# Cross-attention over 1601 keys on one core: side units in other steps, and the set-up in another order

## The chip, the cores and the metric

One Trainium2 chip, one of its cores. The metric is the device time of one execution in microseconds (us), as a median of several runs. The core has a matrix engine (TensorE, PE in the rows; its weight loads are PEld), a vector engine (VectorE, DVE), a scalar engine (ScalarE, ACT), a general engine (GpSimd, POOL) and a queue that issues transfers (SyncE, SP). Each runs its own instructions in order and they meet only in semaphores: an instruction that waits holds up everything that stands behind it on its engine.

## The reference

Eight batches, 256 queries of 256 numbers each, 1601 keys of 256 numbers, 16 heads of 16. Cut to what is computed:

```python
a = layer_norm(audio_kv, gamma, beta)              # (8, 1601, 256)
Q, K, V = heads(hidden @ Wq.T), heads(a @ Wk.T), heads(a @ Wv.T)
scores = einsum('bhtd,bhsd->bhts', Q, K) * 16 ** -0.5
attn = softmax(where(mask, scores, -inf))
out = einsum('bhts,bhsd->bhtd', attn, V).reshape(B, T, D) @ Wo.T
return hidden + tanh(gate) * out
```

All in float32. Audio, weights, K and Q are split into a high part, rounded to what TensorE takes at speed, and the remainder (the low part).

## The kernel before

The keys lie in 13 chunks of 128, the heads in four quads of four. The work of a batch is a body of 52 steps, one for each quad and chunk. In a step TensorE writes two halves of scores (`score`, L576), ScalarE takes their exponentials (L760), and every second step TensorE multiplies the probabilities of two steps by V (`mix`, L616). Between the halves stand the searches: `find` (L596) recomputes scores of a quad that is 18 steps ahead into one of three PSUM banks (`found`), and VectorE takes the maximum of the bank (L791), 32 searches a quad. From these maxima VectorE makes the negated row maximum in three bf16 parts by a chain of small operations (`split_max`, L794). After the last chunk of a quad VectorE copies the mixed sums to SBUF (`mixed_sb`, L952); this is in steps 14, 26, 40 and 0 of the following body.

Everything else is in **side units**, listed by hand in `SIDES` (L84): a step, and the units behind its scores and mixes. TensorE computes a unit in `unit` (L504) into a bank of `sides`; ScalarE (`take`, L692) or VectorE (`take`, L825) empties it. `XT` transposes the normalised audio (XT0 to XT6), `QT` and `QP` make Q, `K0` to `K7` make K in two halves of four pieces, `V0` to `V12` make V, `M` turns the three parts of the maximum into rows of Q, `O` transposes `mixed_sb` and VectorE divides it by the sums into `attn`, `A` transposes `attn`, `F` is the output projection. There are two banks, in turn by the unit's place in the list: a unit waits until the bank's last user, two units earlier, was taken (`free_side`, L487). Most units work for the next batch (`batch_ahead`, L92: 1), those that end in "-" for the one before.

A body runs for b = -1 to 8. In the body of b = -1, the **set-up**, there are no scores, so the two score banks serve as side banks too and the units stand in the order of `FIRST_UNITS` (L102): QT0, QP0 and QP1 in step 0, the rest in their steps. Searches of batch 0 begin in step 34. VectorE first runs `first_normalisation` (L895): statistics of 13 chunks, a power on GpSimd, four small operations (`refine`, L880), 13 normalisations (L351). The weights' low parts (`split_weights`, L817) come in step 12. GpSimd meanwhile fills the K rows with ones (`ones_of_k`, L980), four memsets of which one is done at the start and three behind the power.

SP's queue in a body (L431): K rows of the last quad, text and audio of the batch two ahead (`load_audio`, L351, which waits for XT6 of the batch one ahead), then `load_q` (a store of Q to DRAM, a wait for its landing, loads into Q rows), K rows of quad 0 (`load_k`, L410, 14 transfers each, which waits for K0 to K3 to be taken), output, residual, K rows of quads 1 and 2. The searches of a quad wait for its K rows; K4 may overwrite `k_parts` on ScalarE only when the K rows of quads 0 and 1 have landed (L722).

Of the kernel before, what the change touches and what calls it, by code (L numbers as in the profile page):

```python
# [36 lines left out]
B, T, S, D = 8, 256, 1601, 256  # L37
# [7 lines left out]
SC = -(-S // P)  # L45
# [4 lines left out]
STEPS = QUADS * SC  # L50
# [31 lines left out]


SIDES = {  # L84
# [4 lines left out]
}  # L89


# [7 lines left out]
UNITS = [(step, name.strip("-").rstrip("0123456789"), int(name.strip("-").lstrip("XTKVQPOAFM")), batch_ahead(name))  # L99
         for step, names in sorted(SIDES.items()) for name in names.split()]  # L100

FIRST_UNITS = sorted((at for at, u in enumerate(UNITS) if u[3] == 1), key=lambda at: UNITS[at][1] not in ("QT", "QP"))  # L102

PER = {k: sum(u[1] == k for u in UNITS) for k in {u[1] for u in UNITS}}

STATS_FROM = 20
EPS_STEP = STATS_FROM + SC + 1
REFINE_STEP = EPS_STEP + 2
WEIGHTS_STEP = 12

# [42 lines left out]
def xattn_kernel(nc, x, ctx, mask, wq, wk, wv, wo, gamma, beta, gate, out):  # L153
    with ExitStack() as stack:
# [6 lines left out]
        def sem(name):  # L161
            return stack.enter_context(nc.semaphore(name))
# [18 lines left out]
        audio_hi = sb("audio_hi", [P, DC, S_EVEN], F32R)  # L181
# [63 lines left out]
        rstd_ready = sem("rstd_ready")  # L245
        normed = sem("normed")
        audio_high = sem("audio_high")
        v_mask = sem("v_mask")
        audio_in = [sem(f"audio_in{g}") for g in range(AUDIO_DMAS)]
        text_in = sem("text_in")  # L250
# [38 lines left out]
        def side_units(b, k):  # L289

            def step(u):
                return 0 if b == -1 and u[1] in ("QT", "QP") else u[0]

            return [(u[1], u[2], b + u[3], at) for at, u in enumerate(UNITS)
                    if step(u) == k and 0 <= b + u[3] < B]

        def is_first(n, at):

# [32 lines left out]
        def split_audio(engine, index):  # L331

            whole, where = audio_places(index)
            engine.tensor_tensor(audio_lo[where], whole, audio_hi[where].bitcast(F32),  # L334
                                 ALU.subtract).then_inc(audio_low, 1)
# [323 lines left out]
        def _(act):  # L659
# [32 lines left out]
            def take(kind, index, n, at):  # L692
                side = side_bank(at, n)
                if kind == "XT":
# [4 lines left out]
                    if not last_unit:  # L699
                        group, i = divmod(index, DC)  # L700
# [2 lines left out]
                        spans = [(i, P * (SC - 1), SLAST, P * i) for i in range(DC)]  # L703
                    for i, to, width, frm in spans:
                        whole = audio_t[:, index % WHOLE, SLAST * i * last_unit:SLAST * i * last_unit + width]
                        for tile in (whole, audio_hi[:, i, to:to + width])[:2 if n == 0 else 1]:
                            last = nc.scalar.activation(tile, side[:, frm:frm + width], ACT.Identity,  # L707
                                                        bias=beta_c[:, i:i + 1], scale=gamma_c[:, i:i + 1])
                    last.then_inc(taken["XT"], 1)
# [62 lines left out]
        def _(dve):  # L772
# [52 lines left out]
            def take(kind, index, n, at):  # L825
                side = side_bank(at, n)
                if kind == "K":
                    dve.wait_ge(k_high, PER["K"] * n + index + 1)
                    half, piece = divmod(index, PIECES)
                    lo, hi = CUTS[piece], CUTS[piece + 1]  # L830
                    nc.vector.tensor_tensor(k_parts[:, 1, lo:hi], side[:, 0:hi - lo],  # L831
                                            k_parts[:, 0, lo:hi].bitcast(F32), ALU.subtract)\
                        .then_inc(taken["K"], 1)
                elif kind == "QP":
                    dve.wait_ge(q_high, PER["QP"] * n + index + 1)
                    part = slice(T * index, T * (index + 1))
                    nc.vector.scalar_tensor_tensor(q_parts[:, 1, part], side[:, 0:T], SCALE, q_parts[:, 0, part].bitcast(F32),
                                                   ALU.mult, ALU.subtract).then_inc(taken["QP"], 1)
                elif kind == "O":
                    quad = QUADS * n + index  # L840
                    dve.wait_ge(full["O"], quad + 1)
                    sums = side[:, 0:TC * P].rearrange("p (c j e) -> p c j e", c=TC, j=QUAD)
                    nc.vector.reciprocal(inv_sum[:, :, :], sums[:, :, :, HD]).then_inc(inverted, 1)
                    dve.wait_ge(inverted, quad + 1)
                    width = QUAD * HD
                    nc.vector.tensor_tensor(
                        attn[:, :, width * index:width * (index + 1)].rearrange("p c (j d) -> p c j d", j=QUAD),
                        sums[:, :, :, 0:HD],
                        inv_sum[:, :, :].unsqueeze(3).broadcast_to([P, TC, QUAD, HD]),
                        ALU.mult).then_inc(taken["O"], 1)  # L850
                elif kind == "XT" and n == 0:
                    dve.wait_ge(taken["XT"], index + 1)
                    split_audio(nc.vector, index)
                elif kind == "F":
                    dve.wait_ge(full["F"], PER["F"] * n + index + 1)
                    dve.wait_ge(residual_in, DMA * (n + 1))
                    if n == 0:
                        dve.wait_ge(gate_ready, 1)
                    wait(dve, stored, DMA * n)
                    nc.vector.scalar_tensor_tensor(  # L860
                        result[:, index, :], side[:, 0:D], tanh_gate[:, 0:1], residual[:, index, :], ALU.mult, ALU.add)\
                        .then_inc(taken["F"], 1)
# [12 lines left out]
            def add_eps(n):  # L875
                dve.wait_ge(moments, SC * (n + 1))
                nc.vector.tensor_scalar(var_eps[:, :], mean_var[:, :, 1], EPS, None, ALU.add)\  # L877
                    .then_inc(eps_added, 1)
# [16 lines left out]
            def first_normalisation():  # L895
                for c in range(SC):
                    statistics(0, c)
                    if c > 0:
                        aggregate(0, c - 1)
                aggregate(0, SC - 1)  # L900
                add_eps(0)
                for link in range(4):
                    refine(0, link)
                dve.wait_ge(rstd_ready, 1)
                for c in range(SC):
                    normalise(nc.vector, c)
# [19 lines left out]

            def body(b):
                for k in range(STEPS):
                    if b == -1 and k == WEIGHTS_STEP:
                        split_weights()  # L930
                    pieces = normalisation(b + 2, k)
                    for nb, nq, n, at in searches(b, k):
                        search(nb, nq, n, at)
# [27 lines left out]
        def _(pool):  # L961
# [38 lines left out]
            def body(b):  # L1000
                n = b + 1
                if exists(n) and n > 0:
# [3 lines left out]
                    for u in range(PER["XT"]):  # L1006
# [3 lines left out]
                        pool.wait_ge(audio_high, PER["XT"] * (n - 1) + u + 1)  # L1010
                        split_audio(nc.gpsimd, u)
                if n == 0:
                    for q in range(1, QUADS):
                        ones_of_k(q)
                    pool.wait_ge(taken["MT"], 1)
# [30 lines left out]
```

## Time and profile before

| what | us |
|---|---|
| median of three runs (lowest, highest) | 938.03 (936.74, 939.11) |
| the profiled execution, its own time | 936.41 |
| its span, first to last instruction | 934.6 |
| first score of batch 0 | 101.05 |
| first scores of batches 2 and 3 | 308.55, 412.49 |
| first score of batch 7 | 827.32 |

Starts of the score matmuls cut the span into the set-up, seven bodies of about 104 us each, and a last body with its end. TensorE is busy 855.4 us of the span (92%), VectorE 681.2, ScalarE 629.5, GpSimd 256.4. In a row of a timeline the first number is the start, the second the time until the last of the merged instructions ended, then engine, line, operation and tiles; in brackets the idle time of the engine just ahead of it, and what ended it.

### The profile page before, as it was taken

What the parts mean: (1) busy time and instruction counts of PE and PEld (TensorE: products, weight loads), DVE (VectorE), ACT (ScalarE), POOL (GpSimd) and SP (SyncE); (2) the same over time, 40 slices, a digit from 0 to 9 for tenths busy, and PEclk for the clock granted to TensorE, in tenths of its full rate; (3) what the DMA queues carried; (4) which work ended last, traced back from release to release, by engine and by line L of the source; (5) the groups of instructions that cost most, each with busy time, mean ns of one, the idle gap of its engine ahead of it and who ended that gap; (6) DMA issues with size and microseconds to landing.
All of it is one profiled execution on the core that took longest, in us unless ns stands there. A gap on an engine that the chain in (4) does not pass through costs nothing.

```text
span 934.6 us, 20297 instructions
## 1 busy us (share of the span) xinstructions
PE 855.4 (92%) x7773; PEld 563.1 (60%) x7773; DVE 681.2 (73%) x1656; ACT 629.5 (67%) x1177; POOL 256.4 (27%) x232
## 2 busy tenths in 40 slices
PE   3568999999999999999999999999999999999987
PEld 2546666666566666666666666666666666665543
DVE  7555678777887779777887779777887777787700
ACT  3511577778676876778676867777677867776752
POOL 8026220544016500643016600733025600000000
PEclk9665699999999999999999999999999999999955
DMA  4482557055543457065533457075524447160000
GB/s 140 118 118 40 81 128 108 15 82 140 78 82 44 78 128 132 1 96 138 87 61 54 71 129 127 1 109 138 93 41 55 56 75 114 15 97 1 24 1 11
DMA packets 45408, 72.53 MB, mean 78 GB/s; under 512 B 8808, under 2 KB 39032, under 8 KB 45312
## 3 DMA queue, kind: packets, MB, share of 16 engines
q1 hardware_dynamic: 44624, 71.24, 43.2%
q8 instruction: 62, 1.02, 0.5%
q14 instruction: 34, 0.28, 0.1%
q10 hardware_dynamic: 688, 0.00, 0.0%
HBM read 25.52 MB, written 6.34 MB: 34 GB/s over the span
## 4 chain that ended last, share of the span: by engine, by line
PE 70%; DVE 20%; issue 3%; ACT 3%; SPq 2%; DMA 1%; POOL 0%; ACTq 0%; POOLq 0%
PE found L611 19%; PE mixed L629 18%; PE sides L341 16%; DVE piece_max L791 11%; PE scores L590 9%; PE sides L528 2%; SPq L420 2%; DVE bn L868 2%; PE sides L572 1%; ACT k_parts L726 1%; ACT probs L760 1%; PE sides L554 1%; PE scores L341 1%; DVE mixed_sb L952 1%; DVE audio L351 1%
## 5 line engine op out<-in xcount | busy, mean ns | idle before, releaser
L791 DVE TENSOR_REDUCE piece_max<-found 128x1 f32<-128x400 f32 (+2 forms) x1024 | 543.3, 566 | 113.3 <-PE found L611 109.0
L760 ACT ACTIVATE probs<-scores 128x512 f32<-128x512 f32 x832 | 451.9, 595 | 155.2 <-PE scores L590 153.7
L611 PE MATMUL found<-k_rows,q_rows 52*128 52x400 f32 (+1 forms) x1024 | 350.5, 404 | 26.7 <-DVE piece_max L791 18.3
L590 PE MATMUL scores<-q_rows,k_rows 52*128 52x256 f32 x1664 | 318.0, 318 | 7.1 <-ACT probs L760 6.8
L611 PEld LDWEIGHTS found<-k_rows,q_rows 52*128 52x128 f32 x1024 | 189.8, 190 | 173.2 <-DVE piece_max L791 110.8
L590 PEld LDWEIGHTS scores<-q_rows,k_rows 52*128 52x128 f32 x1664 | 214.6, 190 | 25.2 <-ACT probs L760 16.5
L629 PE MATMUL mixed<-probs,v_rows 128*17 128x256 f32 x3328 | 227.9, 392 | 0.2 <-ACT probs L760 0.2
L629 PEld LDWEIGHTS mixed<-probs,v_rows 128*17 128x17 f32 x3328 | 77.2, 98 | 79.3 <-issue 20.8
L351 POOL TENSOR_SCALAR audio<-audio,mean_var,rstd 128x256 f32<-128x256 f32 x91 | 109.7, 1225 | 28.6 <-DVE rstd L893 28.6
L989 POOL TENSOR_TENSOR rstd<-var_eps,minus_half 128x13 f32<-128x13 f32 x8 | 19.6, 2456 | 329.7 <-DVE var_eps L877 329.7
L831 DVE TENSOR_TENSOR k_parts<-sides,k_parts 128x400 fp32r<-128x400 f32 (+2 forms) x60 | 34.5, 575 | 62.8 <-ACT k_parts L726 62.8
L726 ACT ACTIVATE k_parts<-sides 128x400 fp32r<-128x400 f32 (+2 forms) x60 | 30.4, 507 | 48.1 <-PE sides L341 48.1
L737 ACT ACTIVATE v_rows<-sides,mask_t 128x256 f32<-128x256 f32 (+1 forms) x97 | 46.1, 475 | 23.2 <-PE sides L341 21.1
L341 PE MATMUL sides<-w_hi,audio_hi 128*128 128x256 f32 (+1 forms) x194 | 61.0, 314 | 0.0
L341 PE MATMUL sides<-w_lo,audio_hi 128*128 128x256 f32 (+1 forms) x194 | 54.8, 283 | 0.0
L341 PE MATMUL sides<-w_hi,audio_lo 128*128 128x256 f32 (+1 forms) x194 | 54.6, 282 | 0.0
L334 POOL TENSOR_TENSOR audio_lo<-audio_t,audio_hi 128x512 fp32r<-128x512 f32 (+1 forms) x49 | 52.9, 1079 | 4.0
L341 PE MATMUL sides<-audio_hi,w_hi 128*128 128x400 f32 (+1 forms) x120 | 48.2, 401 | 0.0
L975 POOL MEMSET q_rows<- 3x2048 f32 x16 | 28.8, 1800 | 68.5 <-PE scores L590 67.9
L868 DVE BATCH_NORM_STATS2 bn<-audio 128x6 f32<-128x256 f32 (+1 forms) x104 | 42.8, 414 | 2.8 <-DMA audio<-in_ctx 2.8
L952 DVE COPY mixed_sb<-mixed 128x256 f32<-128x256 f32 x32 | 13.3, 414 | 41.4 <-PE mixed L629 41.4
L1009 POOL CAST audio_hi<-audio_t 128x512 fp32r<-128x512 f32 (+1 forms) x49 | 27.7, 565 | 57.5 <-ACT audio_t L707 57.5
(105 smaller groups left out, 746.1 us busy)
## 6 DMA issues: line engine op xcount, KB each, us to landing
k_rows<-k_parts SPq DMA_DIRECT2D x384, 100.1 KB
audio<-in_ctx SPq DMA_DIRECT2D x24, 512.0 KB, 4.8
q_rows<-q_scratch SPq DMA_DIRECT2D x48, 128.0 KB, 4.5
q_scratch<-q_parts SPq DMA_DIRECT2D x8, 512.0 KB, 3.0
text<-in_x SPq DMA_DIRECT2D x8, 256.0 KB, 2.9
residual<-in_x SPq DMA_DIRECT2D x8, 256.0 KB, 4.2
out_dram<-result SPq DMA_DIRECT2D x8, 256.0 KB, 2.8
k_rows<-bias_scratch SPq DMA_DIRECT2D x64, 13.0 KB
```

What stands on the lines that cost most here:

```text
L334: engine.tensor_tensor(audio_lo[where], whole, audio_hi[where].bitcast(F32), ALU.subtract).then_inc(audio_low, 1)
L341: mm = nc.tensor.matmul(out, stationary(a, i), moving(b, i), start=(at == 0), stop=(at == len(products) - 1))
L351: engine.tensor_scalar(audio[:, c, :], audio[:, c, :], mean_var[:, c, 0:1], rstd[:, c:c + 1], ALU.subtract, ALU.mult).then_inc(normed, 1)
L590: mm = nc.tensor.matmul(scores[:, at % SCORE_BANKS, T * j:T * (j + 1)], k_rows[first:first + ALL_ROWS, 2 * q + j, P * c:P * (c + 1)], q_ro ...
L611: nc.tensor.matmul(found[:, at % FOUND_BANKS, 0:hi - lo], q_rows[first:first + ALL_ROWS, b % 2, pair, P * c:P * (c + 1)], k_rows[first:fir ...
L629: mm = nc.tensor.matmul(mixed[32 * j:32 * j + HD + 1, 0:T], v_rows[:, b % 2, c, QUAD * q + j, :], probs[:, k % PROBS, T * at:T * (at + 1)] ...
L726: nc.scalar.activation(k_parts[:, 0, lo:hi], side[:, 0:hi - lo], ACT.Copy)\
L737: nc.scalar.activation(v_rows[0:rows, n % 2, index, :, 0:HD], side[0:rows, 0:D].rearrange("p (h d) -> p h d", d=HD), ACT.Copy, scale=mask_ ...
L760: nc.scalar.activation(probs[:, k % PROBS, 2 * T * half:2 * T * (half + 1)], scores[:, at % SCORE_BANKS, :], ACT.Exp)\
L791: nc.vector.tensor_reduce(piece_max[:, q % 2, TC * j + c, piece:piece + 1], found[:, at % FOUND_BANKS, 0:width], AX.X, ALU.max).then_inc(f ...
L831: nc.vector.tensor_tensor(k_parts[:, 1, lo:hi], side[:, 0:hi - lo], k_parts[:, 0, lo:hi].bitcast(F32), ALU.subtract)\
L868: nc.vector.bn_stats(bn[0:rows, c, :], audio[0:rows, c, :]).then_inc(stats, 1)
```

## The change

`SIDES` is rewritten: O0, O1, O2, O3 and M3 stand two steps later, A0 four; XT4 stays in step 7, XT5 comes two steps and XT6 four steps later; K4 to K7 and V10 to V12 come two steps later, V3 and V6 come two steps earlier, V9 moves from step 45 to 37, and M2 stands ahead of F1 in step 23. In the set-up all V units come in step 20, behind K3. `split_weights` goes ahead of `refine`. For XT4 to XT6 of batch 0 the high part is a copy on VectorE instead of a second activation on ScalarE. GpSimd's three later fills of K rows wait for the 13 normalisations.

```diff
 SIDES = {
-    1: "O3- XT0 XT1", 3: "A0- QT0", 5: "XT2 XT3", 7: "XT4 XT5", 9: "XT6 QP0", 11: "QP1 M1",
-    13: "K0", 15: "O0 K1", 17: "K2", 19: "K3", 21: "F0-", 23: "F1- M2",
-    25: "V0 V1", 27: "O1 V2", 29: "V3 V4", 31: "V5", 33: "V6 V7", 35: "M3 V8",
-    37: "K4", 39: "K5", 41: "O2 K6", 43: "K7", 45: "V9 V10", 47: "V11", 49: "M0 V12",
+    1: "XT0 XT1", 3: "O3- QT0", 5: "XT2 XT3", 7: "A0- XT4", 9: "XT5 QP0", 11: "QP1 M1", 13: "XT6 K0",
+    15: "K1", 17: "O0 K2", 19: "K3", 21: "F0-", 23: "M2 F1-",
+    25: "V0 V1", 27: "V2 V3", 29: "O1 V4", 31: "V5 V6", 33: "V7", 35: "V8", 37: "M3 V9",
+    39: "K4", 41: "K5", 43: "O2 K6", 45: "K7", 47: "V10", 49: "M0 V11", 51: "V12",
 }
-FIRST_UNITS = sorted((at for at, u in enumerate(UNITS) if u[3] == 1), key=lambda at: UNITS[at][1] not in ("QT", "QP"))
+FIRST_STEP = {"QT": 0, "QP": 0, "V": 20}
+def first_step(unit):
+    return min(FIRST_STEP.get(unit[1], STEPS), unit[0])
+FIRST_UNITS = sorted((at for at, u in enumerate(UNITS) if u[3] == 1), key=lambda at: first_step(UNITS[at]))
+HIGH_BY_ACT = 4
-WEIGHTS_STEP = 12
...
-                        for tile in (whole, audio_hi[:, i, to:to + width])[:2 if n == 0 else 1]:
+                        for tile in (whole, audio_hi[:, i, to:to + width])[:2 if n == 0 and index < HIGH_BY_ACT else 1]:
...
                 elif kind == "XT" and n == 0:
                     dve.wait_ge(taken["XT"], index + 1)
+                    if index >= HIGH_BY_ACT:
+                        whole, where = audio_places(index)
+                        nc.vector.tensor_copy(audio_hi[where], whole).then_inc(first_high, 1)
+                        dve.wait_ge(first_high, index - HIGH_BY_ACT + 1)
                     split_audio(nc.vector, index)
...
                 add_eps(0)
+                split_weights()
                 for link in range(4):
                     refine(0, link)
...
-                    if b == -1 and k == WEIGHTS_STEP:
-                        split_weights()
...
                 if n == 0:
+                    pool.wait_ge(normed, SC)
                     for q in range(1, QUADS):
                         ones_of_k(q)
```

## Rows read from the trace of the kernel before

**Rows 1.** Busy time by stretch: set-up, third body; then clock, DMA share, GB/s.

```profile
0.00:101.05 101.05, 63.30 (x248) 47.69 (x248) 60.71 (x154) 28.89 (x51) 43.96 (x31) 0.67 0.55 106
308.55:412.49 103.94, 99.78 (x969) 65.94 (x970) 82.41 (x204) 77.13 (x146) 33.43 (x32) 1.00 0.48 86
```

**Rows 2.** TensorE's waits, 108 to 863 us: total us, times, longest.

```profile
PE found L611 <- DVE piece_max L791: 12.7, 43, 0.4
PE sides L560 <- DVE mixed_sb L952: 5.6, 14, 0.4
PE sides L528 <- DVE attn L846: 5.1, 6, 0.9
PE sides L554 <- DVE neg_parts L814: 4.2, 7, 0.6
```

**Rows 3.** Timeline of TensorE in the third body, around the units that wait.

```profile
311.43 0.60 PE L528 MATMUL sides<-ident,audio 128*128 128x128 f32 x4
312.87 0.66 PE L528 MATMUL sides<-ident,audio 128*128 128x128 f32 x4 [0.85 <-DVE attn L846]
...
319.40 1.09 PE L528 MATMUL sides<-ident,audio 128*128 128x128 f32 x8
...
339.70 0.41 PE L560 MATMUL sides<-ident,mixed_sb 128*128 128x128 f32 x2 [0.40 <-DVE mixed_sb L952]
...
380.33 0.39 PE L554 MATMUL sides<-ident_bf,neg_parts 128*3 128x128 bf16 x8 [0.60 <-DVE neg_parts L814]
```

**Rows 4.** Timeline of the set-up: GpSimd's fills and VectorE beside and behind them.

```profile
16.09 8.75 POOL L980 MEMSET k_rows<- 128x3328 f32 x3
16.18 0.17 DVE L885 TENSOR_TENSOR newton<-rstd 128x13 f32<-128x13 f32 x1 [2.65 <-POOL rstd L989]
16.60 2.40 DVE L891 TENSOR_SCALAR newton<-newton 128x13 f32<-128x13 f32 x1
19.24 9.59 DVE L351 TENSOR_SCALAR audio<-audio,mean_var,rstd 128x256 f32<-128x256 f32 x13
...
24.92 3.91 DVE L351 TENSOR_SCALAR audio<-audio,mean_var,rstd 128x256 f32<-128x256 f32 x11
```

**Rows 5.** Timeline of the set-up: weights, transposes of audio, SP's transfers.

```profile
14.13 1.08 ACT L671 ACTIVATE w_hi<-found 128x512 fp32r<-128x512 f32 x2
...
29.22 1.11 PE L528 MATMUL sides<-ident,audio 128*128 128x128 f32 x4 [1.21 <-DVE q_parts L837]
...
32.69 0.43 PE L533 MATMUL sides<-ident,audio 65*128 65x65 f32 x2
33.14 1.47 SPq L361 DMA_DIRECT2D audio<-in_ctx  x3
...
37.27 1.28 DVE L821 TENSOR_TENSOR w_lo<-found,w_hi 128x512 fp32r<-128x512 f32 x2
...
42.41 2.71 SPq L406 DMA_DIRECT2D q_rows<-q_scratch  x6
46.95 8.23 SPq L420 DMA_DIRECT2D k_rows<-k_parts  x12
```

**Rows 6.** Busy time in 47 to 50 us, columns as in group 1.

```profile
47.00:50.00 3.00, 3.00 (x28) 3.00 (x27) 3.00 (x16) 1.91 (x4) 0.00 (x0) 1.00 1.20 136
```

**Rows 7.** Timeline of the set-up's second half, K4 to K7 and the first score.

```profile
59.08 1.00 PE L611 MATMUL found<-k_rows,q_rows 52*128 52x402 f32 x3 [7.66 <-issue]
...
68.43 0.51 ACT L726 ACTIVATE k_parts<-scores 128x402 fp32r<-128x402 f32 x1 [4.66 <-DMA k_rows<-bias_scratch]
...
83.92 0.51 ACT L726 ACTIVATE k_parts<-scores 128x399 fp32r<-128x399 f32 x1 [4.65 <-PE scores L341]
...
84.94 2.49 DVE L791 TENSOR_REDUCE piece_max<-found 128x1 f32<-128x402 f32 x5
...
101.05 0.96 PE L590 MATMUL scores<-q_rows,k_rows 52*128 52x256 f32 x3
```

**Rows 8.** Chain of waits, 0 to 160 us: one V unit behind K7.

```profile
88.32 1.28 PE sides L341 x6
```

More of the change, by code:

```diff
@@ L247, in xattn_kernel @@
         audio_high = sem("audio_high")
+        first_high = sem("first_high")
         v_mask = sem("v_mask")
@@ L291, in step @@
             def step(u):
-                return 0 if b == -1 and u[1] in ("QT", "QP") else u[0]
-            return [(u[1], u[2], b + u[3], at) for at, u in enumerate(UNITS)
-                    if step(u) == k and 0 <= b + u[3] < B]
+                return first_step(u) if b == -1 else u[0]
+            units = [(u[1], u[2], b + u[3], at) for at, u in enumerate(UNITS) if step(u) == k and 0 <= b + u[3] < B]
+            return sorted(units, key=lambda u: FIRST_UNITS.index(u[3])) if b == -1 else units
         def is_first(n, at):
```

## The prediction

> **What bounds the kernel now.** First the busy time by stretch [rows 1]: a body of 52 steps takes 103.94 us and TensorE is busy 99.78 of it at a granted clock of 1.00, VectorE 82.41. So in the bodies TensorE sets the time, and only its 4.2 us of idle time can be had without taking work off it. The set-up is another thing: 101.05 us, TensorE busy 63.30, clock 0.67; there the chain of waits decides. Next, TensorE's own waits in the bodies [rows 2]: 12.7 us for VectorE's reductions of searches (43 times), and three waits for small VectorE results: the copy of the mixed sums (14 times), `attn` (6), the parts of the maximum (7). The timeline of one body shows the three in place [rows 3]. Last, the set-up's timeline, read backwards from the first score [rows 7, 8], then SP's transfers [rows 5, 6], then the normalisation in front of them [rows 4].
>
> **The bodies: units moved on.** Step 1 holds O3, XT0 and XT1 on two banks; XT1 gets O3's bank and waits until VectorE has divided O3 into `attn`. The two transposes take from 311.43 to 313.53, 2.10 us, and a pair that doesn't wait (319.40) takes 1.09 [rows 3]: 1.01 us, in bodies 1 to 6, makes 6.1. After the change O3 is the third in the list, its bank's earlier user is XT0 of step 1 and its next one XT2 of step 5. O0 and O2 stand one step behind the copy that they transpose and wait 0.40 us [rows 3], 14 times, 5.6 us [rows 2]; two more steps are some 4 us, and nothing waits for O before the next copy, 12 steps on. M3 stands in the step behind the end of its chain and waits 0.60 us, 7 times, 4.2 us [rows 2, 3]. Now it has two steps more, and two are left to the scores of step 39 that need it; M1 already stands at that distance (11 for 13), and no score waits for M's rows in the view of waits. Sum: 6.1 + 5.6 + 4.2 = 15.9 us.
>
> What comes late next: the searches. VectorE is busy 82.41 of 103.94 us [rows 1], so it can't be the bound on the whole, but TensorE waits for it 43 times already [rows 2]. The bound of what is given back is 0 to 15.9; I take 1.5, near the lower end, since steps 1, 15, 35 and 41 lose VectorE work (reciprocal, division) together with the wait, and since the longest of these waits is 0.4 us. The body's gain: 14.4 us.
>
> Of what else is moved, SP's queue matters: `load_audio` waits for XT6, now step 13 instead of 9, and ahead of Q's store, Q rows and K rows of quad 0 it holds them all back. In the set-up the same chain, from XT6's end (33.12) to the first search (59.08), takes 26.0 us [rows 5, 7]. From step 13 to the searches of step 34 there are 21 steps of 2.0 us, 42 us. Cover 16 us, cost nothing. K7 in step 45 leaves the K rows of quad 2, some 12 us of transfers (46.95 to 59.08), 15 steps until step 8. V12 in step 51 is read from step 12 of the next body on. A0 behind O3 and F0 in step 21 keep their distance.
>
> **The set-up, first part.** Three fills of K rows take 8.75 us from 16.09, 2.92 each [rows 4]. An operation on a 128x13 tile takes 0.17 us (L885), but the one at 16.60 takes 2.40 and ends at 19.00, with the first fill; the 13 normalisations take 9.59 us, while the last eleven, from 24.92 on, when the fills are over, take 3.91, or 0.355 each [rows 4]. So VectorE's scale-and-shift operations stand still until a fill ends. With the fills behind the normalising: 2.40 becomes 0.17, and 9.59 becomes 13 x 0.355 = 4.62. Sum 7.2 us; normalised at 21.6 instead of 28.83.
>
> `split_weights` now lies ahead of `refine`. VectorE is idle there for 2.65 us until the power is done at 16.18 [rows 4]. The high weights are on hand at 14.7 and 15.21, and two splits take 1.28 us [rows 5]: done at about 16.05. Cost nothing; bounds 0 and 1.28.
>
> XT2 waits for VectorE's take of QP0, which lies behind the normalising [rows 5]; it moves from 29.22 to 22.0, XT6's end from 33.12 to 25.9, and with it SP's audio, the Q rows (42.41 to 35.2) and the first search (59.08 to 51.9). That K rows could now be issued right behind the Q rows, 1.8 us sooner than in the gap from 45.12 to 46.95 [rows 5], I count at nothing for quad 0: the DMA engines are full there (share 1.20, packets overlap) [rows 6]. Bounds 0 and -1.8.
>
> For that K3 must be taken 4.5 us after the Q rows' first issue, at 39.7. K0 to K3 took from 38.55, the end of the weights' split, to 46.95, 8.4 us [rows 5]. From 26 on that is 34.4. The fills now run from 21.6 to 30.4, beside the transposes, and the copies of XT4 to XT6 on VectorE may stand behind them until 30.4; then K2 starts at about 31 to 33 and K3 is taken by 37.5. Cost nothing, cover 2 us.
>
> The 13 V units follow in the gap. Nearly the same work in 47 to 50 us ran at clock 1.00 with 28 matmuls in 3 us [rows 6], so six matmuls 0.64 us and 13 units 8.4 us: done at 46. At half clock a unit takes 1.28 us [rows 8], 16.6 us, done at 52 to 54: bounds 0 and 2 us late; I take 0.
>
> **The set-up, second part.** K4 has now 15 searches ahead of it (10 before). VectorE takes 0.49 us for each [rows 7]; from 51.9 the twelfth bank is free at 58.8, K4 is full 3 us later and ScalarE takes it at 61.9. Its other gate, the K rows of quad 1, moves from 68.43 to 61.2 [rows 7]. From there K4 to K7 go in a ring: TensorE computes a K unit, ScalarE and VectorE take it, VectorE only then goes on to searches that TensorE must get rid of before the next unit. Three rounds took 83.92 - 68.43 = 15.5 us [rows 7]; I keep that: K7 at 77.4. Before, 20 searches, V9 to V12 and M0 lay between this and the first score at 101.05, 17.1 us [rows 7]; now 15 searches and M0: 1.0 until VectorE is free (83.92 to 84.94), 13 reductions of 0.49, 0.5 for the chain of the maximum, 0.4 for the search: 8.3 us, the first score at 85.7. The V units would have cost 4 x 1.28 = 5.1 [rows 8]. The set-up's gain: 15.4 us.
>
> **Sum.** The profiled execution took 936.41 us: 936.4 - 15.4 - 14.4 = 906.6. It lies 1.6 us below the median of the runs shown, 938.03; so I give 908.2 for the median. The end behind the last body has the same units in the same order, only in later, otherwise empty steps: nothing.
>
> **The rivals.** (1) VectorE's reductions take back the bodies' gain: a search waits wherever the small wait stood. For it: 43 such waits [rows 2]. Against: VectorE idle for a fifth of a body [rows 1]. Then 936.4 - 15.4 = 921.0, and 922.6 for the median. (2) The ring of K4 to K7 runs at the full clock, because TensorE now has no gap of 7.66 us ahead of it [rows 7] but V units up to the searches. A V unit at 1.00 is half of one at 0.5 [rows 6, 8]; a K unit, with 400 columns for 256, is some 2.0 us at half clock (1.28 x 400 / 256), and four of them would lose 1.0 us each: 904.2. Against: if the V units are quick, the gap is still some 5 us. (3) The fills hold up not only the copies but all of VectorE's work on XT. Splits begin at 30.4, seven of 0.65 and three copies are done at 36, K3 at 41 to 42, V units at 50 to 58, and the first search comes up to 6 us late: 914. Against: L885 takes 0.17 us 0.1 us after a fill began [rows 4]; it has two inputs in SBUF, as the splits have. The Trainium skill, "SBUF — State Buffer", section "Who interferes with whom", has the rule for this: copies and scalar operations of VectorE compete with any GpSimd instruction for a shared port pair, one with two SBUF inputs only with a GpSimd instruction that reads SBUF, and a fill reads nothing. The rule speaks against the copies of XT4 to XT6, and by it this rival falls; rows 4 agree on scalar operations (2.40 us against 0.17) and on L885; no row shows a copy. (4) Slower than before: SP's chain behind XT6. If it takes over 42 us in a body (26.0 in the set-up), each further us delays the searches of step 34 by one, in seven bodies. Past 46 us the 29.8 us of gain are gone; at twice the measured, 52, it costs 70 us, and the median is 978. Against: the DMA share in a body is 0.48 [rows 1], and in the set-up the chain ran with the engines full. (5) Both gains fall away, each for its own reason, and nothing can be measured: 937.
>
> **How the numbers follow.** Forecast 0.60, rival (1) 0.13, (2) 0.10, (3) 0.11, (4) 0.03, (5) 0.03. About 0.3% is what a measurement of this kernel can tell from no change. Faster 0.94, same 0.03, slower 0.03. The range: the set-up's bounds (up to 2 us of late V units, 1.3 of the splits, 1.8 of transfers, rival 2's 4 below) and half of what the bodies may give back make 899 to 921; rivals (1), (4), (5) and little else are outside.
>
> **What would show it.** After: normalisations without one over 1 us, all done near 21.6; the first search near 52, the first score near 86; a body of about 101.7 us; no rows of TensorE waiting for `mixed_sb`, `attn` or `neg_parts`, and no more than some 14 us for reductions. The prediction is wrong if a fill still meets the normalising, if the first score comes later than 90, or if a body takes over 103 us.

## The result and the profile after

The changed kernel takes 898.38 us (median of four runs, 896.31 to 903.52), the kernel before 937.49 in the same session (936.74 to 939.11). The ratio is 0.9589 (95% interval 0.9546 to 0.9631): 39.1 us faster, where 29.8 had been forecast, and 0.6 us below the low end of the range. The sign was right, the size was not.

Busy time by stretch of the kernel after (columns as in [rows 1]): the set-up, the third body, and a piece of the first body:

```profile
0.00:87.48 87.48, 62.10 (x247) 46.48 (x248) 56.48 (x157) 27.06 (x47) 44.26 (x31) 0.70 0.55 111
292.98:393.24 100.26, 98.97 (x969) 65.72 (x969) 81.88 (x203) 76.94 (x145) 33.64 (x32) 1.00 0.52 90
133.40:143.70 10.30, 10.30 (x70) 7.19 (x62) 6.34 (x19) 5.38 (x10) 0.00 (x0) 0.50 0.83 137
```

Beside [rows 1] the set-up is 13.57 us shorter (forecast 15.4) and the third body 3.68 (forecast 2.2). All three lines are from the profiled execution, which is the slowest of the four, 903.52 us. In the stretch of the third line TensorE has a granted clock of 0.50, the lower of its two levels, 1.2 GHz. The first body takes 105.17 us with it, the next five 100.27 to 100.60.

| | before | after | difference |
|---|---|---|---|
| first score | 101.05 | 87.48 | -13.6 |
| first body | 103.61 | 105.17 | +1.6 |
| bodies 2 to 7, together | 622.7 | 601.0 | -21.7 |
| rest | 107.3 | 108.1 | +0.8 |
| span | 934.6 | 901.7 | -32.9 |

The stretch at 0.50 costs the first body 3.3 us. It lies in steps 22 to 26, here after and before:

```profile
131.35:144.83 13.48, 13.10 (x102) 8.52 (x102) 9.52 (x29) 7.67 (x15) 0.00 (x0) 0.62 0.84 129
145.83:156.01 10.18, 9.65 (x102) 6.09 (x102) 9.22 (x29) 7.63 (x15) 0.00 (x0) 1.00 0.86 138
```

Without it the first body would have won 1.7 us; it has no O3, A0 and F of an earlier batch, so it can't win all that the others do. The execution would then have won 32.9 + 3.3 = 36.2 us, an estimate from these rows; the medians show 39.1. Where the other 2.9 us come from is not shown: only one execution has a trace. The mean granted clock of the other three is 0.949, 0.945 and 0.951, against 0.935 in this one, and what a different clock can do is seen in the last body with the end, the same units in all kernels: 108.1 us at a mean clock of 0.79 here, 98.9 at 0.92 in the trace of M3 moved alone (below).

TensorE's waits in the kernel after, 108 to 860 us (total, times, longest), the only two:

```profile
PE found L620 <- DVE piece_max L800: 9.5, 31, 0.4
PE scores L599 <- ACT probs L769: 3.2, 7, 0.7
```

Against [rows 2], the waits for `mixed_sb`, `attn` and `neg_parts` are gone, and the searches' waits have gone down with them, from 12.7 to 9.5 us, where 1.5 us more had been expected. Those for the exponentials went up, from 1.5 to 3.2 us.

Timeline of the set-up after:

```profile
17.02 4.29 DVE L360 TENSOR_SCALAR audio<-audio,mean_var,rstd 128x256 f32<-128x256 f32 x13
...
21.37 8.90 POOL L992 MEMSET k_rows<- 128x3328 f32 x3 [5.48 <-DVE audio L360]
...
26.34 1.11 DVE L864 CAST audio_hi<-audio_t 128x512 fp32r<-128x512 f32 x1
...
27.49 0.69 DVE L343 TENSOR_TENSOR audio_lo<-audio_t,audio_hi 128x512 fp32r<-128x512 f32 x1
...
28.10 2.45 DVE L864 CAST audio_hi<-audio_t 128x512 fp32r<-128x512 f32 x1
...
34.83 2.72 SPq L415 DMA_DIRECT2D q_rows<-q_scratch  x6
...
37.65 8.77 SPq L429 DMA_DIRECT2D k_rows<-k_parts  x12
...
52.55 1.00 PE L620 MATMUL found<-k_rows,q_rows 52*128 52x402 f32 x3 [8.10 <-issue]
...
62.87 0.51 ACT L735 ACTIVATE k_parts<-scores 128x402 fp32r<-128x402 f32 x1 [17.91 <-PE scores L350]
...
78.36 0.51 ACT L735 ACTIVATE k_parts<-scores 128x399 fp32r<-128x399 f32 x1 [4.66 <-PE scores L350]
...
87.48 0.96 PE L599 MATMUL scores<-q_rows,k_rows 52*128 52x256 f32 x3
```

The normalisations take 4.29 us where they took 9.59 [rows 4], the fills follow them, and Q rows leave at 34.83 instead of 42.41 [rows 5]. The first search comes 6.5 us earlier, K7's take 5.6, the first score 13.6 [rows 7]. Each of these is one trace against one. Six traces of kernels with the same set-up (before, and five of the experiments: O0 to O2, M3, O3 and A0, O0 alone, M2 first) have their first score at 99.35 to 101.30 us, so a difference of 2 us in a milestone of the set-up tells little.

### The profile page after: what moved, and what is told of

It is laid out like the page before. It is cut to its first block, busy times and chain, and to the rows that moved or that the text cites. A ratio compares the mean times of both kernels' runs of the same rounds, so it can differ in the third digit from the quotient of the medians.

```text
span 901.7 us, 20295 instructions
## 1 busy us (share of the span) xinstructions
PE 853.8 (95%) x7773; PEld 563.2 (62%) x7773; DVE 673.2 (75%) x1659; ACT 626.3 (69%) x1173; POOL 258.0 (29%) x232
## 3 DMA queue, kind: packets, MB, share of 16 engines
q8 instruction: 62, 1.02, 0.5%
## 4 chain that ended last, share of the span: by engine, by line
PE 86%; DVE 6%; ACT 3%; issue 3%; DMA 1%; POOL 0%; SPq 0%; ACTq 0%
PE found L620 24%; PE mixed L638 22%; PE sides L350 18%; PE scores L599 12%; DVE piece_max L800 3%; PE sides L537 2%; PE sides L556 2%; PE sides L581 2%; ACT k_parts L735 1%; PE sides L569 1%; PE sides L563 1%; ACT probs L769 1%; PE scores L350 1%; DVE k_parts L840 1%; DMA text<-in_x 1%
## 5 line engine op out<-in xcount | busy, mean ns | idle before, releaser
L620 PEld LDWEIGHTS found<-k_rows,q_rows 52*128 52x128 f32 x1024 | 192.8, 191 | 169.1 <-DVE piece_max L800 108.2
L350 PEld LDWEIGHTS sides<-w_hi,audio_hi 128*128 128x128 f32 (+1 forms) x194 | 36.1, 186 | 10.6 <-issue 7.0
```

Source lines behind the costliest of these rows:

```text
L350: mm = nc.tensor.matmul(out, stationary(a, i), moving(b, i), start=(at == 0), stop=(at == len(products) - 1))
L620: nc.tensor.matmul(found[:, at % FOUND_BANKS, 0:hi - lo], q_rows[first:first + ALL_ROWS, b % 2, pair, P * c:P * (c + 1)], k_rows[first:fir ...
```

## The experiments

Diffs are against the kernel before unless another is named. Of the bodies, the third is compared throughout (103.94 before). Where a kernel was timed once, its body and its milestones carry the verdict, not the total.

### The two halves alone

The list without the rest (`SIDES` as after, everything else as before):

> The new list of units alone; order of the set-up's V units, weights' split, copies and fills as before. Theory A (the bodies gain 3.6 us each from the list, more than TensorE's idle rows showed): bodies of 100.3 us from the second on, first score at about 94 to 99 us (only V10 to V12 stand otherwise in the set-up), time about 905 to 910 us. Theory B (part of the bodies' gain comes from the other parts of the change): bodies of 101.5 to 102.5 us, time about 915 to 925 us.

The set-up of after with the old list:

```diff
 # after.py
-    1: "XT0 XT1", 3: "O3- QT0", ...
+    1: "O3- XT0 XT1", 3: "A0- QT0", ...
```

> The old list with the set-up's other parts (fills behind the normalising, weights' split ahead of refine, copies on VectorE, all V units in step 20). Theory A: bodies of 103.9 us as before, first score at 84 to 88 us, time 921 to 925 us. Theory B: bodies of 102 us or less, time 910 us or less.

The list gave 912.59 us (ratio 0.9756, 0.9738 to 0.9775), the set-up 921.44 (0.9858, 0.9832 to 0.9885). The product is 0.9618, within its uncertainty the whole change's 0.9589. The third body of the list alone, then of the set-up alone:

```profile
303.52:403.88 100.36, 99.08 (x969) 65.82 (x968) 81.85 (x203) 76.93 (x145) 33.65 (x32) 1.00 0.51 89
```

```profile
294.86:398.81 103.95, 99.79 (x969) 65.95 (x970) 82.40 (x204) 77.13 (x146) 33.50 (x32) 1.00 0.48 86
```

The body of the list alone is as its theory A has it; its time and its first score (99.40) came out above what was expected. So the 3.6 us of a body come from the list and nothing else, and the set-up's gain (first score at 87.86) doesn't need the list. What is to be explained lies within the list.

### Do the searches' reductions hold anything back?

The maxima are taken over half of each piece; this leaves out half of the reduction, and the maximum is that of the other half alone.

```diff
-tensor_reduce(piece_max[...], found[:, at % FOUND_BANKS, 0:width],
+tensor_reduce(piece_max[...], found[:, at % FOUND_BANKS, 0:width // 2],
```

> The kernel before, but VectorE reduces only the first half of each search's columns, so each reduction takes some 0.35 us in place of 0.57; half of the maximum's candidates are left out. Theory A (waits for VectorE cost more than TensorE's idle rows show, because its row runs on while the next search stands): bodies become shorter by more than the 1.8 us of idle time that the rows give to reductions, to 101 us or less. Theory B (the rows show the whole of these waits): bodies of 102.1 us or more.

901.8 us, a body of 99.55. Its third body, and its wait for reductions there:

```profile
296.92:396.47 99.55, 98.13 (x969) 65.66 (x969) 58.31 (x204) 77.06 (x146) 33.51 (x32) 1.00 0.51 90
```

```profile
PE found L611 <- DVE piece_max L791: 0.2, 1, 0.2
```

The same row of the kernel before, in its third body:

```profile
PE found L611 <- DVE piece_max L791: 2.0, 7, 0.4
```

The body is 4.39 us shorter, more than all of TensorE's idle time before (4.16). Only 2.74 of it are idle time; the other 1.65 stood in TensorE's busy time, 99.78 against 98.13 us for the same 969 matmuls, at the same clock. So **TensorE's busy time holds waits that no row calls idle**. This run alone leaves a rival, that the shorter reductions disturb the matmuls less; in the version faster than both, below, VectorE's work is that of after and TensorE's busy time still falls, from 98.97 to 97.93 us. The Trainium skill, "Trainium Kernel Development and Optimization", section "Performance Expectations", calls matmul busy time a bad metric for how close a kernel is to its roofline, because matmuls are pipelined; this pair of rows agrees that it is no measure of what is left to gain. The busy share of the weight loads is one of the two metrics that it recommends instead, and their busy time hardly moves: 65.94 against 65.66.

### The named waits, one at a time

O0, O1 and O2 one step pair later, and M3 one step pair later:

```diff
-    15: "O0 K1", 17: "K2",    27: "O1 V2", 29: "V3 V4",    41: "O2 K6", 43: "K7",
+    15: "K1", 17: "O0 K2",    27: "V2", 29: "O1 V3 V4",    41: "K6", 43: "O2 K7",
```

> The kernel before with O0, O1 and O2 alone two steps later (steps 17, 29, 43). By the prediction's term: 0.40 us for O0 and for O2, nothing for O1, bodies of 103.1 us. By theory A (each wait also hides time in which TensorE's row runs on, some 0.2 us): 1.0 to 1.3 us off a body, 102.7 or less.

```diff
-    35: "M3 V8", 37: "K4",
+    35: "V8", 37: "M3 K4",
```

> The kernel before with M3 alone two steps later (step 37). By the prediction's term: 0.60 us off a body, 103.3 us. By theory A: 0.8 us or more off, 103.1 or less. Rival: the searches behind it take it back, 103.8.

Times 932.57 and 926.27 us, bodies 104.01 and 103.91: neither gained anything, and both expectations missed. (The second one's time lies 8 us under the 934.45 of before in the same session; its trace has the difference in the set-up, 99.8 us, and in the end, 98.9, not in the bodies.) The waits did go: steps 15 and 41 are 0.60 and 0.61 us shorter, step 35 is 0.99 shorter. These lengths hold more than the wait, since a unit takes its own matmuls along: 0.17 us for O0 and O2, by which steps 17 and 43 are longer, and 0.32 for M3. But a new wait replaced each. In the first, step 29 is 1.02 longer; TensorE's waits in its third body show why:

```profile
PE sides L341 <- DVE attn L846: 1.0, 1, 1.0
```

Step 29 now holds O1, V3 and V4 on two banks, so V4 gets O1's bank and waits for the division: the same fault as XT1's in step 1 before. In the second, M3 ahead of K4 in one step delays K4's take, since ScalarE takes M3 first, and steps 36 to 38 are 0.98 us longer, M3's own 0.32 among it; in step 38, timeline of the fourth body:

```profile
489.57 0.44 PE L611 MATMUL found<-k_rows,q_rows 52*128 52x400 f32 x1 [0.49 <-DVE piece_max L791]
```

O3 and A0 one step pair later, without moving XT4 and XT5:

```diff
-    1: "O3- XT0 XT1", 3: "A0- QT0", 5: "XT2 XT3", 7: "XT4 XT5",
+    1: "XT0 XT1", 3: "O3- QT0", 5: "XT2 XT3", 7: "A0- XT4 XT5",
```

> The kernel before with O3 in step 3 behind XT0 and XT1, and A0 in step 7. By the prediction's term: 1.01 us off a body that has both (the second to the seventh), 102.9 us. By theory A: 1.3 us or more, 102.6 or less.

932.81 us, body 103.75, where 102.9 had been expected. Step 1 is 1.28 us shorter. 0.27 of it are O3's own two transposes, gone to step 3; this is the start of O3 and of XT0 in step 1 of the kernel before, fourth body:

```profile
415.09 0.44 PE L560 MATMUL sides<-ident,mixed_sb 128*128 128x128 f32 x2
415.36 0.60 PE L528 MATMUL sides<-ident,audio 128*128 128x128 f32 x4
```

The other 1.01 is the wait of XT1, just what the prediction had; step 2 gives back 0.14. But step 7 is 0.91 longer, 0.49 of it A0's own transposes (425.41 to 425.90): three units stand on two banks again, and XT5 waits for A0's, which ScalarE empties:

```profile
426.76 0.44 PE L528 MATMUL sides<-ident,audio 128*128 128x128 f32 x2 [0.25 <-ACT attn_t L750]
```

O0 alone shows what such a move gives when no bank is taken over:

```diff
-    15: "O0 K1", 17: "K2",
+    15: "K1", 17: "O0 K2",
```

> The kernel before with O0 in step 17 and nothing else. The prediction's term for it, 0.40 us off a body: 103.5. Theory A (waits hide some 0.2 us more than their idle time): 103.3. Rival (given back by the searches): 103.8.

929.25 us, body 103.52: -0.42, the forecast's 0.40. Step 15 wins 0.59, step 17 is 0.17 longer. That is no wait given back but O0 itself, which now stands there, 0.20 us ahead of K2; step 17, fourth body:

```profile
444.42 0.44 PE L560 MATMUL sides<-ident,mixed_sb 128*128 128x128 f32 x2
444.62 0.43 PE L341 MATMUL sides<-audio_hi,w_hi 128*128 128x400 f32 x1
```

### The moves counted at nothing

XT5 and XT6 later, the rest as before:

```diff
-    7: "XT4 XT5", 9: "XT6 QP0", 11: "QP1 M1", 13: "K0",
+    7: "XT4", 9: "XT5 QP0", 11: "QP1 M1", 13: "XT6 K0",
```

> The kernel before with XT5 in step 9 and XT6 in step 13. The prediction counted this at nothing: bodies of 103.9 us. By theory A the search of step 10 that waits 0.36 us for VectorE (whose small operations of steps 8 and 9 take 0.95 and 0.77 us beside GpSimd's work on XT) waits no more: 0.5 us off, 103.4. If the wait stands there in any order: 103.9.

931.78 us, body 103.19: -0.75, where the forecast had none. Step 10 lost 0.63 us, among it a wait of 0.36. Step 7 lost 0.44, XT5's own transposes; steps 8, 9, 11 and 13 are 0.06 to 0.14 longer each, and 9 and 13 hold the units that were moved. Timeline of the kernel before, fourth body, steps 8 to 10, VectorE's chain of the maximum and GpSimd's low parts of the audio:

```profile
429.64 0.95 DVE L809 TENSOR_TENSOR neg_rest<-neg_max,neg_parts 128x8 f32<-128x8 f32 x1
431.56 0.77 DVE L814 TENSOR_TENSOR neg_parts<-neg_rest,neg_parts 128x8 bf16<-128x8 f32 x1
...
429.29 1.28 POOL L334 TENSOR_TENSOR audio_lo<-audio_t,audio_hi 128x512 fp32r<-128x512 f32 x1
431.21 1.09 POOL L334 TENSOR_TENSOR audio_lo<-audio_t,audio_hi 128x512 fp32r<-128x512 f32 x1
```

The same chain with XT5 and XT6 moved:

```profile
428.28 0.91 DVE L812 CAST neg_parts<-neg_rest 128x8 bf16<-128x8 f32 x1
429.58 0.16 DVE L814 TENSOR_TENSOR neg_parts<-neg_rest,neg_parts 128x8 bf16<-128x8 f32 x1
...
427.88 1.28 POOL L334 TENSOR_TENSOR audio_lo<-audio_t,audio_hi 128x512 fp32r<-128x512 f32 x1
```

An operation on 128x8 takes 0.16 us alone (L814 in the second fence) and 0.77 to 0.95 beside GpSimd. Each long one ends with a GpSimd operation: 429.64 + 0.95 = 430.59 against 429.29 + 1.28 = 430.57; 431.56 + 0.77 = 432.33 against 431.21 + 1.09 = 432.30. Spreading the XT units leaves one such stall where there were two.

The list cut in two, first the lines of steps 1 to 13, then those of steps 25 to 51:

```diff
-    1: "O3- XT0 XT1", ..., 13: "K0",
+    1: "XT0 XT1", 3: "O3- QT0", 5: "XT2 XT3", 7: "A0- XT4", 9: "XT5 QP0", 11: "QP1 M1", 13: "XT6 K0",
```

> The kernel before with the new list's steps 1 to 13 alone (O3 and A0 later, XT5 and XT6 spread). The prediction's terms: 1.01 us off a body (the wait of XT1), 102.9. By the sum of the single steps seen so far (1.15 in steps 1 and 2, 0.6 in step 10): 1.7 to 1.9 us off, 102.0 to 102.2.

```diff
-    25: "V0 V1", 27: "O1 V2", ..., 49: "M0 V12",
+    25: "V0 V1", 27: "V2 V3", 29: "O1 V4", ..., 49: "M0 V11", 51: "V12",
```

> The kernel before with the new list's steps 25 to 51 alone (O1, O2, M3, V and K units). The prediction's terms: 0.40 (O2) and 0.60 (M3), 1.0 us off a body, 102.9. If the spreading of the V units takes waits of searches away as well: 1.4 us or more off, 102.5 or less. If what M3 gains is given back where K4 is taken, as when M3 was moved alone: 103.4 or more.

The first: 928.81 us, body 102.41, -1.53 (1.7 to 1.9 expected). The second: 925.61, body 102.95, -0.99, which is what the forecast gave O2 and M3, 0.40 + 0.60; V and K units move in these lines too, so that O2 and M3 make up the 0.99 is not shown unit by unit. The steps between hold O0 (-0.42) and one more move, M2 ahead of F1:

```diff
-    23: "F1- M2",
+    23: "M2 F1-",
```

> The kernel before with M2 ahead of F1 in step 23 and nothing else. Theory C (ScalarE takes M2, 1.19 us, late, so the exponentials of step 24 start 0.7 us late, and TensorE's scores of steps 24 and 25 wait for a bank while the search's row still runs, which no idle time shows): steps 24 and 25 shorter by 0.37 and 0.33, bodies of 103.2 to 103.3 us. Rival (the 0.7 us come only together with O0's move or the V units): bodies of 103.8 to 104.0.

934.94 us in one run, body 103.26, -0.68: step 24 lost 0.37, step 25 0.31. (The total says less than the bodies here: 7 x 0.68 would be 4.8 us.) Timeline of steps 23 to 25 in the fourth body, before:

```profile
461.63 1.19 ACT L744 ACTIVATE q_rows<-sides 3x512 fp32r<-3x512 f32 x2 [1.18 <-PE sides L554]
462.85 1.09 ACT L760 ACTIVATE probs<-scores 128x512 f32<-128x512 f32 x2
...
463.12 0.44 PE L611 MATMUL found<-k_rows,q_rows 52*128 52x400 f32 x1
463.50 0.50 PE L590 MATMUL scores<-q_rows,k_rows 52*128 52x256 f32 x2
...
463.99 0.38 PE L590 MATMUL scores<-q_rows,k_rows 52*128 52x256 f32 x1
```

And with M2 first:

```profile
461.32 1.19 ACT L744 ACTIVATE q_rows<-sides 3x512 fp32r<-3x512 f32 x2
462.87 1.08 ACT L760 ACTIVATE probs<-scores 128x512 f32<-128x512 f32 x2 [0.36 <-PE scores L590]
...
463.88 0.44 PE L611 MATMUL found<-k_rows,q_rows 52*128 52x400 f32 x1
463.88 0.56 PE L590 MATMUL scores<-q_rows,k_rows 52*128 52x256 f32 x3
```

Step 24's scores start at 461.52 before and at 462.27 in the second trace, which lies 0.75 us later here; step 25's start at 463.50 and 463.88, only 0.38 later: the 0.37 us won. Before, ScalarE waits 1.18 us for M2, takes it until 462.82 and starts the exponentials of step 24 the moment it is done, 1.33 us behind the start of their scores. With M2 first it is 0.60, and ScalarE is the one who waits, 0.36 us. So before, these exponentials stood 0.7 us behind in ScalarE's queue. TensorE's next scores waited for the bank that they empty (`score`, L576, waits for the exponentials of the bank's last user): the last exponentials end at 462.85 + 1.09 = 463.94, and the second half of step 25's scores starts 0.05 us later, at 463.99. TensorE's row shows no idle time there, it runs through with the search.

The parts add up: 1.53 + 0.42 + 0.68 + 0.99 = 3.62 us a body, and the list alone gives 103.94 - 100.36 = 3.58.

### The set-up, taken apart

The wait of the fills alone:

```diff
                 if n == 0:
+                    pool.wait_ge(normed, SC)
                     for q in range(1, QUADS):
                         ones_of_k(q)
```

> The kernel before, with only GpSimd's three later fills behind the 13 normalisations. If the fills alone hold VectorE up: normalised at about 21.4 us, the first search at about 52, the first score about 6 to 8 us sooner than 101.05, that is 93 to 95; bodies of 103.9; time about 929. Rival (the weights' split, which still stands behind XT6, or the V units take the gain back): first score at 97 or later, time 933 or more.

929.53 us, body unchanged (103.92). Timeline of its set-up:

```profile
51.48 1.00 PE L611 MATMUL found<-k_rows,q_rows 52*128 52x402 f32 x3 [7.47 <-issue]
...
94.09 0.55 PE L590 MATMUL scores<-q_rows,k_rows 52*128 52x256 f32 x1
```

The first search comes 7.6 us earlier and the first score 7.0: this one line is about half of the set-up's gain. The other half is V. After, with V in its steps again:

```diff
-FIRST_STEP = {"QT": 0, "QP": 0, "V": 20}
+FIRST_STEP = {"QT": 0, "QP": 0}
```

> The changed kernel with the V units of the set-up in the steps of the list instead of step 20. If V in the gap is what the second part of the set-up gains: first search at 52.5 us as in the changed kernel, K7 taken 0 to 3 us later than 79.5, first score some 5 to 7 us later, 92 to 95; bodies unchanged at 100.3. Rival (K4 to K7 set the time whatever stands between): first score at 89 or earlier.

905.2 us, body 100.30. Timeline of its set-up:

```profile
65.93 0.51 ACT L735 ACTIVATE k_parts<-sides 128x402 fp32r<-128x402 f32 x1 [4.31 <-PE sides L350]
...
94.36 0.58 PE L599 MATMUL scores<-q_rows,k_rows 52*128 52x256 f32 x1
```

Without V in the gap K4's take is 3.06 us later and the first score 6.88 us: V's place gives 3.1 ahead of K7 and 3.8 behind it. After, V's thirteen units are taken from 36.02 to 44.96, 0.71 us apart; the prediction had them done at 46.

### A version faster than both

Two things were left in the kernel after. In the set-up Q's store and rows stand behind the audio on SP, which waits for XT6; Q doesn't need XT6. And VectorE's take of a K unit stands ahead of that step's searches, whose banks TensorE needs next. Against after:

```diff
 # SP, body b
+                if b == -1:
+                    load_q(0)
                 ...            # text, audio
-                load_q(b + 1)
+                if b >= 0:
+                    load_q(b + 1)
 # VectorE: K units are taken one step later, behind that step's searches
+                late = []
...
-                    for unit in side_units(b, k):
+                    for unit in late:
+                        take(*unit)
+                    late = [u for u in side_units(b, k) if u[0] == "K"]
+                    for unit in side_units(b, k):
+                        if unit[0] != "K":
+                            take(*unit)
```

> The changed kernel with two more steps. In the set-up SP stores and loads Q ahead of the audio of batch 1, and VectorE takes each K unit one step later, behind the searches of the next step. Q rows then start at about 25 us instead of 34.8, the K rows right behind K3 (36.4), the first search at 48 to 50 instead of 52.55; in the ring of K4 to K7 VectorE works on searches while ScalarE takes the K unit, 4.0 to 4.5 us a round instead of 5.16: first score at 80 to 84. In the bodies the two searches that wait 0.34 us (steps 14 and 40) wait no more: 99.5 to 100.2. Time 885 to 893. Rival (the bank of a K unit comes free too late): bodies of 101 or more, time 900 or more.

**879.84 us** (879.38 to 884.04), ratio to before 0.942 (0.939 to 0.945). Timeline of its set-up, then its third body, then its wait for reductions there:

```profile
25.55 2.70 SPq L415 DMA_DIRECT2D q_rows<-q_scratch  x6
...
36.65 8.73 SPq L429 DMA_DIRECT2D k_rows<-k_parts  x12
...
48.59 0.60 PE L623 MATMUL found<-k_rows,q_rows 52*128 52x402 f32 x3 [3.43 <-issue]
...
82.18 0.96 PE L602 MATMUL scores<-q_rows,k_rows 52*128 52x256 f32 x3
```

```profile
280.74:379.14 98.40, 97.93 (x969) 65.74 (x969) 81.81 (x203) 76.93 (x145) 33.61 (x32) 1.00 0.51 90
```

```profile
PE found L623 <- DVE piece_max L803: 0.3, 1, 0.3
```

Q rows leave 9.3 us earlier than in after, K rows 1.0, yet the first search comes 4.0 earlier: from the issue of K rows to the first search it takes 11.94 us, against 14.90 after. Whether K rows lose time because they are issued right behind Q rows is not shown. The three kernels that do so (after, V at its steps, the set-up alone) take 14.90, 14.36 and 14.17 us, the six with the set-up of before 11.94 to 13.95, with 3.4 to 4.5 us between the first issue of Q rows and that of K rows, 2.8 in the three. The longest of these is O3 and A0 moved:

```profile
46.69 8.57 SPq L420 DMA_DIRECT2D k_rows<-k_parts  x12
...
60.64 1.01 PE L611 MATMUL found<-k_rows,q_rows 52*128 52x402 f32 x3 [9.47 <-DMA k_rows<-bias_scratch]
```

The time and the bodies came out below what was expected (885 to 893 and 99.5 to 100.2 us), the first search and the first score within it. A body is 1.86 us shorter still, although VectorE has the same work (81.81 us): only the order has changed.

## Why the prediction was right or wrong

**The named waits: right in place and in size.** XT1's wait measures 1.01 us for 1.01, O0 0.42 for 0.40, the lines that hold O2 and M3 0.99 for 1.00. The rows that name a wait gave its price.

**The step that failed: "only its 4.2 us of idle time can be had without taking work off it", and with it the other moves of the list, counted at nothing.** M2 ahead of F1 was not weighed at all and gave 0.68 us a body; XT's units were followed only through SP's queue, where the cover held, and spreading two of them alone gave 0.75. M2's gain is in no row of [rows 2]; the stall that the XT units make is there only as one of 43 waits for reductions, and that small operations beside GpSimd cause it the row doesn't say. So a sum made from that view couldn't find them. The same sentence set the ceiling too low: a body of after has 2.87 us less idle time (4.16 against 1.29) and 0.81 less busy time for the same matmuls, and the version faster than both is 5.54 us shorter, past the 4.2. The range had no term for such a gain: below the forecast it counted 1.8 of transfers, rival (2)'s 4 and the 1.5 not given back, which make 900.9, given as 899.

**What the searches take back: sized with the wrong sign on the whole.** Forecast 1.5 us over the run. Behind a removed wait step 2 does give back 0.14 us (not steps 17 and 43, whose 0.17 is the moved unit itself), but the other moves let VectorE and ScalarE come on time, and the searches' waits fell by 3.2 us [rows 2]. Rival (1) falls with it; the halved reduction shows that it named a real cost (4.39 us a body hang on the reductions), only not one that this change raises.

In sum the third body was forecast at 1.01 + 0.80 + 0.60 - 0.21 = 2.20 us, and the parts measure 3.62: +0.52 in steps 1 to 13, where 1.01 became 1.53, M2 +0.68, nothing given back +0.21. Over the run, bodies 2 to 7 won 21.7 us where six times 2.2 makes 13.2, which is 8.5 of the 9.3 us between forecast and measurement. The set-up fell 1.8 short and the end is 0.8 longer; the first body would have won 1.7 without the stretch at 0.50, 0.5 more than the 1.2 that the forecast leaves it. The rest, the 2.9 us between the median and this one execution, stays open.

**The set-up's first part: right.** Normalised at 21.31 (forecast 21.6), XT6 at 25.59 (25.9), Q rows at 34.83 (35.2). The splits cost nothing. The copies of XT4 and XT5 did stand, 1.11 and 2.45 us; K3 was taken at 36.41, within the forecast's 37.5. Rival (3) falls on the line between them: the split, with two inputs, took 0.69 us while a fill ran, and the copies around it waited for a fill's end (the three fills end near 24.3, 27.3 and 30.3, 8.90 / 3 = 2.97 us apart; 26.34 + 1.11 = 27.45 and 28.10 + 2.45 = 30.55). This is as the rule cited in the prediction says, from the Trainium skill, "SBUF — State Buffer", section "Who interferes with whom"; the bodies' stalls beside `audio_lo`, a GpSimd operation that reads SBUF, agree with its other half.

**K rows behind Q rows, "I count at nothing": not refuted.** From the Q rows' issue to the first search it took 17.72 us, 16.67 before, a loss of 1.05 where the bounds were 0 and -1.8. But the six kernels with the set-up of before take 16.27 to 18.25, and the three with K rows right behind Q rows 16.98 to 17.72. No gain is seen, and a loss can't be told from the scatter.

**The set-up's second part: 15.4 forecast, 13.6 measured.** The first score came 1.8 us late: 0.65 of it at the first search, 0.3 at K4, and 0.8 behind K7, where 9.12 us passed for the 8.3 worked out. This is one trace, and the six with the set-up of before differ by 2 us in their first score; part of that is the clock: in four of them it is 1.00 for 3.4 us between K7's take and the first score, which then lie 15.8 to 15.9 us apart and not 17.1. So the set-up's sum is as right as one trace can tell. Rival (2) falls, since the ring from K4 to K7 took 15.49 us at a granted clock of 0.50, as before; a gap of 8.10 us ahead of the first search is still there. That its length isn't TensorE's alone shows in the version faster than both: 13.82 us (59.15 to 72.97) at the same 0.50, with K's take behind the searches.

**Rivals (4) and (5)**: TensorE's waits in the bodies name no transfer, so SP's chain held up no search; and both gains were there.

**The end: "nothing".** 0.8 us longer, at a mean clock of 0.79 against 0.81; that is less than what the clock does to it elsewhere (98.9 us at 0.92).

## What to carry to other kernels

Idle rows of the busiest engine give a price for the waits that they name, but no ceiling: lay the starts of the same steps of two kernels side by side, and follow each moved unit to the engine that empties its bank, and to what that engine does next. With few banks in turn, a unit moved one step can hand its bank, and its wait, to a neighbour: two single moves lost most or all of their gain to the unit that got the moved unit's bank, a third to a late take, and all three kept it in the list, where the neighbours moved too. Among instructions in order, one that only has to be done soon belongs behind those on which the busiest engine waits next.

## What the runs showed of the hardware

A small VectorE operation on 128x8 numbers takes 0.16 us, and up to 0.95 beside a GpSimd operation on SBUF, with which it ends; a copy from SBUF to SBUF waits likewise for a fill (2.45 us), and a two-input operation doesn't (0.69 us).

The granted clock fell to 0.50 in the kernel after for 10.30 us (133.40 to 143.70), although TensorE was busy for all of it and for 9.50 of the 10.40 us ahead:

```profile
123.00:133.40 10.40, 9.50 (x93) 5.91 (x92) 8.61 (x26) 7.26 (x14) 0.00 (x0) 1.00 0.83 109
```

Such a stretch of 3.4 to 10.3 us, between 133 and 152 us, is in the traces of after and of six experiments (the list alone, V at its steps, O0 to O2, XT5 and XT6 late, steps 1 to 13, M2 first) and not in those of before and of the other eight; steps 1 to 13 has a second one in its fifth body (103.98 us against 102.4). Kernels with the whole new list are on both sides, and so are kernels with one or two moved units; what sets it off stays open. In after it costs 3.3 us, 13.48 against 10.18 for the same steps, part of the 5.1 by which the profiled execution lies above the median.
